# A graph network's attention layer: gathered rows in a ring of four chunks instead of five

**Profile.** How to read it: one execution, slowest core, us unless ns; L and a number is a source line. 1 busy time by engine, 2 the same in 40 slices (tenths; PEclk the granted TensorE clock), 3 DMA queues, 4 the chain that set the end, 5 groups by cost and what they waited for, 6 DMA issues and landing times. The chain is left out here.

```text
span 2683.0 us, 54144 instructions
## 1 busy us (share of the span) xinstructions
PE 2379.7 (89%) x13136; PEld 1935.3 (72%) x13136; DVE 2163.3 (81%) x3985; ACT 1356.6 (51%) x4106; POOL 1612.6 (60%) x1673
## 2 busy tenths in 40 slices
PE   2987888888888888888799599999999999999989
PEld 1655566566566566565674399999999999999978
DVE  5338888888888888887684489999999999999952
ACT  1335555555555555554004555555555555555546
POOL 0007777777777777774400277777777777777720
PEclk9997999999999999999899799999999999999989
DMA  5338888888888888884403333333333333333352
GB/s 173 141 131 252 252 254 250 250 252 250 250 252 251 247 253 252 246 251 141 127 0 124 128 109 109 108 109 108 109 109 107 109 109 108 109 106 109 108 162 76
DMA packets 241530, 441.86 MB, mean 165 GB/s; under 512 B 77684, under 2 KB 140284, under 8 KB 241343
## 3 DMA queue, kind: packets, MB, share of 16 engines
q0 software_dynamic: 106496, 327.26, 40.0%
q1 hardware_dynamic: 134975, 113.95, 14.0%
HBM read 401.08 MB, written 39.96 MB: 164 GB/s over the span
## 5 line engine op out<-in xcount | busy, mean ns | idle before, releaser
L1550 POOL DMA_INDIRECT y_c<-y_table,idx_c x832 | 793.8, 954 | 456.5 <-issue 243.1
L914 POOL DMA_INDIRECT kv_b<-kv_table,idx_b x832 | 790.8, 950 | 453.2 <-issue 249.8
L1702 PEld LDWEIGHTS ps_c_c<-sel_c,msg_c 128*128 128x128 f32 x3328 | 453.1, 192 | 0.0
L1702 PE MATMUL ps_c_c<-sel_c,msg_c 128*128 128x38 f32 x3328 | 444.4, 259 | 0.0
L1169 PE MATMUL ps_q_b<-qw_b,selT_b 128*128 128x256 f32 x1664 | 411.9, 391 | 21.9 <-ACT selT_b L1096 21.9
L1699 PE MATMUL ps_c_c<-sel_c,msg_c 128*128 128x152 f32 x1664 | 404.0, 325 | 1.0 <-DVE msg_c L1592 1.0
L1183 PE MATMUL ps_p_b<-kv_b,sel_b 128*80 128x264 f32 x1664 | 403.0, 391 | 0.0
L1687 PE MATMUL ps_w_c<-fc_c,hid_c 128*128 128x256 f32 x1664 | 396.2, 381 | 0.0
L1640 ACT ACTIVATE sel_c<-iota,dst_rel 128x38 f32<-128x38 f32 x832 | 203.4, 316 | 333.6 <-PE ps_c_c L1702 333.6
L1169 PEld LDWEIGHTS ps_q_b<-qw_b,selT_b 128*128 128x128 f32 x1664 | 313.1, 193 | 73.2 <-issue 23.0
L1687 PEld LDWEIGHTS ps_w_c<-fc_c,hid_c 128*128 128x128 f32 x1664 | 318.3, 191 | 43.9
(11 more groups left out here) (133 smaller groups left out, 2927.0 us busy)
## 6 DMA issues: line engine op xcount, KB each, us to landing
rows_b<-dst_rows SPq DMA_DIRECT2D x104, 256.0 KB, 4.1
kv_b<-kv_table,idx_b POOLq DMA_INDIRECT x832, 3.8
qw_b<-q_table SPq DMA_DIRECT2D x104, 128.0 KB, 4.9
y_c<-y_table,idx_c POOLq DMA_INDIRECT x832
x_sb<-in_x SPq DMA_DIRECT2D x10, 1280.0 KB, 13.5
kv_table<-o_sb SPq DMA_DIRECT2D x50, 256.0 KB, 2.0
q_table<-o_sb SPq DMA_DIRECT2D x50, 128.0 KB, 1.9
y_table<-y_sb SPq DMA_DIRECT2D x50, 128.0 KB, 1.7
```

The costliest lines, as they stand in the source:

```text
L914: gp.indirect_dma_start(kv[:, r, t, :], None, kv_table, bass.IndirectOffsetOnAxis(ap=idx[:, r, t:t + 1].bitcast(U32), axis=0)).then_inc(S. ...
L1550: gp.indirect_dma_start(y[:, m, t, :], None, y_table, bass.IndirectOffsetOnAxis(ap=idx[:, q, k * TS + t:k * TS + t + 1].bitcast(U32), axis ...
L1702: mm = pe.matmul(out[:, (4 + m) * W:(5 + m) * W], msg[:, u, t, m * P:(m + 1) * P], at[:, 0, :], start=False, stop=t == t1 - 1, skip_group_ ...
```

**Starting point.**

| | value |
|---|---|
| time, median of 3 | 2681.51 us (2681.07 to 2685.05) |
| profiled execution | 2685.08 us |
| its span | 2683.0 us |
| mean granted TensorE clock | 0.977 |
| PE busy, of the span | 2379.7 us (89%) |
| DVE busy | 2163.3 us (81%) |
| ACT busy | 1356.6 us (51%) |
| POOL busy | 1612.6 us (60%) |
| from 500 to 700 us: PE, DVE, POOL busy | 168.43, 174.26, 151.56 us of 200 |
| the same stretch: granted clock | 1.00 |

**Computes.**

```python
h = relu(layernorm(x))
q, k, v = (h @ W.T + b for W, b in ((Wq, bq), (Wk, bk), (Wv, bv)))   # [6250, 8 heads, 32]
sim = (q[dst] * k[src]).sum(-1) / sqrt(32)                            # per edge and head
m = segment_max(sim, dst)
p = exp(sim - m[dst])
agg = segment_sum(p / segment_sum(p, dst)[dst] * v[src], dst)
x = x + agg @ Wo.T + bo
# second layer: gathers y[src], multiplies by edge weights, sums by dst (not touched)
```

**Change tried.** The ring of gathered rows and the rings of indices and flags have four slots. The lists of sources are loaded two chunks ahead of the chunk at which SyncE stands, and not three; each still waits for the gathers of two chunks back. SyncE's loop over the batches has bounds for 52 = 13 x 4 batches. The loops of the other engines take R from the same constant. What a ring slot is waited for is the same line as before (`wait_then(gp, S.part, c - R + 1, turn_pool)`), with R = 4. The class `AttentionSignals` serves a variant for other graphs, which doesn't run here; it only names fewer semaphores.

```diff
--- before.py
+++ after.py
@@ -50,7 +50,7 @@
 UNROLL = 4
 BATCH = 2 * TILES
 BATCHES = EDGE_TILES // BATCH
-SLOTS = 5
+SLOTS = 4
 LINE = P // 2 + 1
 
 
@@ -438,8 +438,8 @@
 
 
     def __init__(self, b):
-        self.idx, self.kv, self.kv_used = b.idx[0:4], b.kv[0] + b.kv[1], b.kv[2] + b.kv[3]
-        self.rows, self.rows_used, self.new, self.new_used = b.rows, b.kv[4], b.new[0:2], b.new[2:4]
+        self.idx, self.kv, self.kv_used = b.idx[0:4], b.kv[0], b.kv[1]
+        self.rows, self.rows_used, self.new, self.new_used = b.rows, b.kv[2], b.new[0:2], b.new[2:4]
         self.zero, self.blank = b.zero, b.blank
         self.farT, self.selT, self.far, self.sel = b.farT, b.selT, b.far, b.sel
         self.q, self.mul, self.score, self.scoreT = b.q, b.mul, b.score, b.scoreT
@@ -867,7 +867,7 @@
                              (own_tile[:, :], a["own_tile"]), (own_head[:, :], a["own_head"]),
                              (head_rows[:, :], a["head_rows"])):
                 sp.dma_start(dst, src).then_inc(S.inputs, 16)
-            for c in range(1, 3):
+            for c in range(1, R - 2):
                 sp.dma_start(idx[:, c, :], src_d[c, :, :]).then_inc(S.idx[c], 16)
 
             def flags(b, m, i):
@@ -879,12 +879,12 @@
 
             def chunk(c, m, i):
 
-                if exists(c + 3):
+                if exists(c + R - 2):
                     if exists(c - 2):
                         for h in range(2):
                             sp.wait_ge(S.kv[(m - 2) % R][h], 16 * HALF * (2 * i + (m - 2) // R + 1))
-                    sp.dma_start(idx[:, (m + 3) % R, :], src_d[bass.ds(c + 3, 1), :, :].rearrange("a p t -> p (a t)")
-                                 ).then_inc(S.idx[(m + 3) % R], 16)
+                    sp.dma_start(idx[:, (m - 2) % R, :], src_d[bass.ds(c + R - 2, 1), :, :].rearrange("a p t -> p (a t)")
+                                 ).then_inc(S.idx[(m - 2) % R], 16)
                 n0 = sp.value_load(K.first[0:1, bass.ds(c * TILES, 1)], min_val=0, max_val=N_NODES)
                 if exists(c - 2):
                     sp.wait_ge(S.q, 2 * (c - 2) + 2)
@@ -899,9 +899,9 @@
                     chunk(2 * R * i + 2 * j + 1, 2 * j + 1, i)
 
             body(0)
-            with sp.Fori(1, BATCHES // R) as i:
+            with sp.Fori(1, BATCHES // R - 1) as i:
                 body(i)
-            body(BATCHES // R, BATCHES % R)
+            body(BATCHES // R - 1)
 
         @block.gpsimd
         def _(gp):
```

**Predicted.** GpSimd's gathers set the pace before; with four slots a closed loop of about 28.0 us would. 395 us on 2682 us make 3077 at full clock; 100 us for half clock lead to 3175 us, 8 in 10 between 3070 and 3270.

**Effect.** The kernel now needs 16.3% more time.

| | before | after |
|---|---|---|
| time, median | 2683.24 us | 3118.86 us (3118.52 to 3120.41) |
| ratio, 95% interval | | 1.1625 [1.1605, 1.1645] |
| span of the profiled execution | 2683.0 us | 3116.7 us |
| mean turn of the edge loop (two chunks) | 20.09 us | 28.64 us |
| first gather of chunk 5 | 250.45 us | 268.75 us |

The kernel is 435.6 us slower. A turn is the time from the first gather of an odd chunk to that of the next odd one; the mean is over the 49 turns from chunk 5 to chunk 103, read from the starts of all 832 gathers.

The account below looks back on a forecast made before the run.

Parts of the forecast that it names:

- GpSimd set the pace before: First layer's edge loop: each of 832 gathers takes 0.95 us and 0.30 us of issue, a batch of two chunks 20.06 us.
- A closed loop of about 28.0 us: Edge loop, two chunks' gathers to the odd chunk's sums: 7.9 us more on each of about 50 batches, 395 us.
- A half clock that costs 100 us: TensorE idles over 5 us a turn and drops to half clock in most turns: roughly 2 us a turn, 100 us.
- The start: Start of the edge loop: no term of its own, only 7.9 us on each of about 50 batches.
- The even chunk's wait: Edge loop: chunk 50's gathers would wait for the sums of chunk 46, which end 5.6 us too late.
- the odd wait: Edge loop: chunk 51's gathers would wait for the sums of chunk 47, 7.8 us too late; this wait closes the loop.

**Why the prediction was right in its course and too high in its sum.**

**The main cause.** With four slots GpSimd may gather a chunk only once the chunk four before it has been summed. That closes a loop of dependences around two chunks: gathers of an odd and an even chunk, the landing of the last, the maxima, the second half of the odd chunk's sums (which the program places behind those maxima), and then the next odd gather. The loop takes 28.6 us, where GpSimd's own pace is 20.1 us. With five slots, everything else as before, and only this wait moved to four chunks back, the kernel took 3123.38 us against 2685.45: the whole loss. That the maxima stand in the loop is read from the rows (the sums' second half starts 0.17 us after the maxima's transpose); no run put those sums ahead of the maxima. 49 turns of 28.64 - 20.09 = 8.55 us make 419 us, the start of the loop 18 more (chunk 5 begins at 268.75 instead of 250.45 us), and the end gives 4 back, which makes the 434 us between the spans.

**GpSimd set the pace before: right.** The prediction took 20.06 us a turn from 0.95 us and 0.30 us of issue for each of sixteen gathers (its rows add up to 20.0); the turns of before were 20.09 us, and all waits for a slot together cost 4.5 us.

**A closed loop of about 28.0 us: right, 0.6 short.** The prediction added 18.8 us to the last issue, 3.95 to its landing, 5.07 from the landing to the end of the odd sums, and 0.2 for the semaphore, all but the last read off rows of before. In one turn of the kernel after (from 698.61 us), first gather to landing took 22.43 us (22.75 forecast), landing to the end of the sums 5.07 (5.07), and the end of the sums to the next gather 0.81, not 0.2. That 0.2 had no row behind it, and it is most of what the turn lacked. Four of the 49 turns had one gap between gathers that was 1.4 us longer (29.7 to 29.95 us), and in a fifth (29.8 us) the last gather took 1.25 us longer to land, which the sum didn't have. Over the loop this step was 32 us too small. The page "Perfetto Trace Analysis" of the Trainium skill says of gathers from GpSimd (section "DMA Instruction — SWDGE (GPSIMD)") that the profiler's end is the end of descriptor generation and not of the data. The traces agree: a gather's row is 0.95 us long and VectorE gets its rows 3.7 us after the start. A sum by the rows' ends alone would have cut the loop by 2.75 us.

**A half clock that costs 100 us: the step that failed.** The prediction saw that TensorE would idle over 5 us a turn and that the clock would then fall, and put 2 us a turn on the half of the odd sums and the queries and even sums behind it; by its own loop only that half counts. TensorE did idle 5.25 us, and the clock did fall: its mean in the loop went from 1.00 to 0.85, and the query matmuls of half a chunk took 3.78 us in the slow stretch, against 1.99 in the fast one. But the slow stretch holds the transposed scores, queries and the first half of the odd sums, which have slack: VectorE still waits 0.65 and 1.37 us for rows behind the scores, and TensorE itself idles before the maxima, 0.40 us in the turn read and 0.19 us in the tightest. The clock is back by 724 us: the odd half behind the maxima took 1.94 us in all 49 turns, and the landing of the last gather was followed by the next odd gather after 5.90 to 6.07 us in all 49. What lay in the loop was at full clock, so the term measured 0 and not 100 us. The clock can get into the loop: with eight needless matmuls in the idle stretch the mean clock was higher, 0.92, yet the same half was slow in 22 of 49 turns and those took 29.94 us against 28.59 of the others; the kernel took 3150.75 us. The page "TensorE: Matmul & The Clock Gate" of the Trainium skill (section "HAM oscillation — how this bites in real kernels") describes a matmul loop whose waits for DMA throw the clock back in every iteration. This trace agrees on the fall: in the turn read TensorE idles from 709.5 to 714.7 us, the granted clock is 0.57 from 712 to 714 us, 0.50 to 722 us, and back at 1.00 after 724 us. Here the falls cost no time, as they met only work with slack.

**The start: only in part.** The prediction has it only as a fiftieth turn, 8 us; it cost 18, as the gathers of chunks 4 and 5 both waited, 8.6 and 9.7 us over their 10.

**The sum.** 495 us were forecast and 434 measured on the spans: 100 too much for the clock, 32 and 10 too little for the turn and the start, 4 too much for the end. The errors partly offset each other. The forecast with the clock term, 3175 us, lies 56 us above the 3118.86 measured, and the sum without it, 3077, 42 us below; the stated range, 3070 to 3270, held both, so the time alone doesn't tell whether the clock costs anything.

**The even chunk's wait.** The prediction found it 5.6 us too late, but built the loop on the odd wait. That was right for the changed kernel: the even gather followed the odd one at once. It is not free, only hidden. With five slots and the odd chunks alone waiting four back the kernel took 3107.91 us, with the even ones alone 3106.8 us. For the even wait alone 3002 us had been worked out by the same kind of sum at full clock. There the clock did reach the loop: the half of the sums behind the maxima took 3.41 us in the mean in 45 of 49 turns. Eight matmuls put into TensorE's idle stretch of that kernel were to take the clock out of the loop and did not (that half still took 3.53 us in the turn read, the kernel 3117.87 us), so what the clock costs there is read from rows and not shown by a run.

**The index lead, not in the prediction's sum.** With five slots and the lists of sources loaded two chunks ahead, all else as before, the time was 0.9995 [0.9986, 1.0005] of the time before.

**What to carry to other kernels.**

The depth of a ring isn't judged by how seldom its wait shows up, but by the slack behind it: take the start of a transfer and the end of the work that frees the slot one place later, and if the second comes after the first, add up the closed loop, with landing and release. Where it is longer than the pace, every turn pays the difference (here 28.6 against 20.1 us, although the old wait had cost 4.5 us in all). Put the release of the slot into that sum with a measured time, here 0.81 us. A slower clock counts only for the instructions that stand in that loop, so say which of them run in the slow stretch before pricing it. Here it cost nothing in the changed kernel, but it did stand in the loop of the five-slot kernel whose even chunks alone waited four back.

**What the runs showed of the hardware.**

A higher mean clock can go with a longer time: 0.92 and 3150.75 us with needless matmuls added to the four-slot kernel, against 0.85 over the same stretch and 3118.86 us without. With those matmuls, an idle stretch of 2.3 us before the maxima was followed by a half of the sums of 3.28 us in one turn, and one of 2.2 us by a half of 1.94 us in another; what decides between them was not found. The release of a slot, from the modelled end of the last matmul of the sums to the start of the next gather, took 0.81 us in all 49 turns of the changed kernel and 0.81 to 0.82 us in the five-slot kernel whose even chunks alone wait four back.
